# Second x, third scales, table products and index adds moved in a fused decoder layer

**Profiler page.** The page is one execution under the profiler, slowest core; times in us unless marked ns, Lnnn a source line. Parts: engine busy times, 40 slices in busy tenths (PEclk is TensorE's granted clock), DMA queues, the critical chain, the costliest instruction groups (busy, mean ns, idle before and its releaser), DMA issues.

```text
span 457.1 us, 9065 instructions
## 1 busy us (share of the span) xinstructions
PE 421.5 (92%) x3127; PEld 394.9 (86%) x3127; DVE 341.2 (75%) x792; ACT 293.2 (64%) x760; POOL 250.7 (55%) x326
## 2 busy tenths in 40 slices
PE   5779999899999999999999999999999987999684
PEld 2768999799999999999989999989899986787473
DVE  1376946988887876778879878799889875675766
ACT  2275534577777679987778778778769764453421
POOL 5184423499988776877445463055575432724333
PEclk9998979999999999999999999999999998999869
DMA  4517899345565666001333341026423000000011
GB/s 137 138 52 230 190 132 239 94 87 111 115 108 118 139 176 210 2 1 47 94 95 114 113 106 27 1 70 102 122 66 93 2 1 0 1 1 0 2 47 46
DMA packets 41171, 39.21 MB, mean 86 GB/s; under 512 B 7165, under 2 KB 39645, under 8 KB 40669
## 3 DMA queue, kind: packets, MB, share of 16 engines
q1 hardware_dynamic: 38120, 36.62, 33.2%
q0 software_dynamic: 2624, 1.72, 2.3%
q10 hardware_dynamic: 380, 0.30, 0.2%
HBM read 35.39 MB, written 3.22 MB: 84 GB/s over the span
## 4 chain that ended last, share of the span: by engine, by line
PE 59%; DVE 15%; ACT 9%; POOL 8%; issue 7%; DMA 1%; ACTq 0%; POOLq 0%; DVEq 0%
PE qk_ps L658 5%; PE qk_ps L660 4%; PE qk_ps L659 4%; PE ptp L717 4%; PE out_ps L658 3%; PE score L658 3%; PE score L659 3%; PE score L660 3%; PE o_ps L658 3%; PE o_ps L660 3%; PE o_ps L659 3%; PE out_ps L660 3%; PE out_ps L659 3%; PE v_ps L658 2%; PE v_ps L659 2%
## 5 line engine op out<-in xcount | busy, mean ns | idle before, releaser
L516 POOL TENSOR_SCALAR prob<-prob,rinv 128x256 f32<-128x256 f32 x128 | 82.2, 678 | 114.5 <-DVE rinv L1315 114.4
L503 POOL TENSOR_TENSOR w_lo<-code,w_hi 128x512 fp32r<-128x512 f32 x55 | 79.8, 1453 | 29.8 <-ACT w_hi L1060 29.5
L658 PE MATMUL qk_ps<-xt_hi,w_hi 128*128 128x256 f32 x256 | 79.4, 310 | 6.7 <-DVE qk_lo L1321 3.0
L1321 DVE SCALAR_TENSOR_TENSOR qk_lo<-qk_ps,bias,qk_hi 128x256 fp32r<-128x256 f32 x128 | 55.8, 477 | 24.7 <-ACT qk_hi L1091 24.2
L660 PE MATMUL qk_ps<-xt_hi,w_lo 128*128 128x256 f32 x256 | 73.5, 287 | 0.0
L659 PE MATMUL qk_ps<-xt_lo,w_hi 128*128 128x256 f32 x256 | 73.4, 287 | 0.0
L1099 ACT ACTIVATE o_hi<-o_ps,bias 128x256 fp32r<-128x256 f32 x64 | 30.5, 477 | 58.2 <-PE o_ps L660 58.0
L1081 ACT ACTIVATE prob<-score,negmax 128x256 f32<-128x256 f32 x128 | 59.9, 478 | 7.6 <-DVE negmax L1333 7.4
L1091 ACT ACTIVATE qk_hi<-qk_ps,bias 128x256 fp32r<-128x256 f32 x128 | 54.0, 477 | 14.9 <-PE qk_ps L660 14.7
L658 PEld LDWEIGHTS qk_ps<-xt_hi,w_hi 128*128 128x128 f32 x256 | 49.8, 194 | 8.3 <-DVE qk_lo L1321 4.0
L1333 DVE TENSOR_REDUCE negmax<-score 128x2 f32<-128x512 f32 x64 | 43.6, 682 | 10.6 <-PE score L660 10.0
(11 more groups left out here) (302 smaller groups left out, 1288.2 us busy)
## 6 DMA issues: line engine op xcount, KB each, us to landing
code<-in_L_attn_wq_codes SPq DMA_DIRECT2D x14, 256.0 KB, 2.6
code<-in_L_attn_wv_codes SPq DMA_DIRECT2D x14, 256.0 KB, 2.6
code<-in_L_attn_wo_codes SPq DMA_DIRECT2D x14, 256.0 KB, 2.8
scal<-in_L_attn_wo_scales SPq DMA_DIRECT2D x56, 64.0 KB, 2.5
scal<-in_L_attn_wq_scales SPq DMA_DIRECT2D x52, 64.0 KB, 3.6
code<-in_L_attn_wk_codes SPq DMA_DIRECT2D x13, 256.0 KB, 2.7
scal<-in_L_attn_wk_scales SPq DMA_DIRECT2D x52, 64.0 KB, 3.7
scal<-in_L_attn_wv_scales SPq DMA_DIRECT2D x52, 64.0 KB, 3.4
```

The costliest lines, as they stand in the source:

```text
L503: pool.tensor_tensor(weights(c, w_lo_sb), code[c % STAGES][:, :], weights(c, w_hi_sb).bitcast(F32), ALU.subtract).then_inc(w_lo["pool"], 1)
L516: pool.tensor_scalar(prob[n % 2][:, q, :], prob[n % 2][:, q, :], rinv[n % 2][:, q:q + 1], 1.0, ALU.mult, ALU.mult).then_inc(prob_made, 1)
L658: pe.matmul(dst, lh, rh, start=start, stop=False)
L1321: dve.scalar_tensor_tensor(qk_lo[n % 2][:, m, :], qk_ps[:, m, :], bias[:, at:at + 1], qk_hi[n % 2][:, m, :].bitcast(F32), ALU.add, ALU.sub ...
```

**Timings so far.**

| | before |
|---|---|
| median of 3 runs | 460.72 us (459.81 to 461.65) |
| the profiled execution | 458.85 us, its span 457.1 us |
| PE busy | 421.5 us, 92% |
| DVE busy | 341.2 us, 75% |
| ACT busy | 293.2 us, 64% |
| POOL busy | 250.7 us, 55% |
| mean granted clock of PE | 0.972 |

**Reference program.**

```python
# B, S, D = 4, 256, 256; 16 heads of 128; 8 experts, 64 atoms, 2048 indices
w = codes * jnp.repeat(scales, 32, axis=0)           # for q, k, v and o
q, k, v = x @ wq + bq, x @ wk + bk, x @ wv + bv
attn = softmax(q @ k.T / sqrt(128))                  # by head
x = layernorm(x + (attn @ v) @ wo + bo)
# a SmoothQuant int8 gate/up/down layer with the weights of this batch entry
x = layernorm(x + expert(x, gate_up_weight, down_weight))
# feed-forward: a sparse weight table by expert, routed to the top 2
deltas = softmax(expert_atom_weights) @ atoms        # 8 x 64 @ 64 x 2048
weighted = deltas * sigmoid(importance)
rows, cols = mask_idx // 256, mask_idx % 256         # indices may be equal
vals = einsum('tk,tks->ts', rw, weighted[top_idx])
contrib = segment_sum((x[:, cols] * vals).T, rows, num_segments=256)
x = layernorm(x + x @ W.T + contrib.T)
```

**Modification.** The second x is turned, and split in high and low parts, one step earlier (step -2 instead of -1). The spread, scaling and splitting of the third group of codes (group 2) move from ahead of the first step into step -2. Group 5 is prepared a step earlier. The bias adds on GpSimd go a step later and behind the weight halves. PE gets 6 turns of the identity before the first x and 5 after it, into a bank that nothing reads yet. The 16 products with the atoms and the 16 sums over equal indices go in twos in 8 slots, not in fours in 4; the sums begin ten slots later (44, not 34), the index adds twelve slots later (63, not 51) and come every 5 slots, not 6. The load of the table and its splitting go one slot later.

```diff
--- before.py
+++ after.py
@@ -62,7 +62,7 @@
 
 def prep_step(c):
 
-    return FIRST - 1 if c < 3 else max(c - 5, -1) if c < 8 else c - 6 if c < 32 else c if c < 44 else c + 4
+    return FIRST - 1 if c < 3 else max(c - 6, -1) if c < 6 else c - 5 if c < 8 else c - 6 if c < 32 else c if c < 44 else c + 4
 
 
 def low_step(c):
@@ -124,12 +124,12 @@
 STATS3_AT, RSTD3_AT, NORM3_AT = behind((80, 82, 102, 110), (81, 83, 103, 111), (88, 89, 106, 114))
 STORE = 1
 
-IDX_TURN, MIX_TURN, ATOMS_MM, SAME_MM = 15, 20, 24, 34
+IDX_TURN, MIX_TURN, ATOMS_MM, SAME_MM = 15, 20, 24, 44
 ZERO_AT, FFN_IN = 12, 24
 WT_AT = [100, 108]
-SCATTER_AT = 51
-RAW_AT = 144
-WALL_AT = 157
+SCATTER_AT, SCATTER_BY = 63, 5
+RAW_AT = 145
+WALL_AT = 158
 
 
 def program(nc, a, out):
@@ -590,7 +590,7 @@
                                                  ident[:, :], ALU.add)
                     ins.then_inc(i_added, 1)
                 for t in range(NS_TILES):
-                    if s == SCATTER_AT + PER * t:
+                    if s == SCATTER_AT + SCATTER_BY * t:
                         scatter(t)
                 for m in range(CHUNKS * KT):
                     if s == WALL_AT + 4 * m + 2:
@@ -625,18 +625,15 @@
                         power(2 + g, [t // 2])
 
             lower(0)
-            lower(2)
             for n in range(FIRST, STEPS + 1):
+                if n == FIRST + 1:
+                    lower(2)
                 for c in range(8, NG):
                     if low_step(c) == n and lowered_by(c) == "pool":
                         lower(c)
                 tail(PER * n)
                 if 0 <= n + 1 < STEPS:
                     normalise(n + 1)
-                if n == -1:
-                    add_bias(0)
-                if n == 0:
-                    add_bias(1)
                 tail(PER * n + 1)
                 tail(PER * n + 2)
                 tail(PER * n + 3)
@@ -644,6 +641,8 @@
                 for c in groups_at(n):
                     if c < 8 and lowered_by(c) == "pool":
                         lower(c)
+                if n in (0, 1):
+                    add_bias(n)
                 if n == 1:
                     pool.dma_start(idx_row[:, :], a["L0_ffn_mask_idx"].rearrange("(a n) -> a n", a=1)
                                    .broadcast_to([P, NS])).then_inc(rows_in, 16)
@@ -940,19 +939,19 @@
                     pe.wait_ge(mix_made, 1)
                     pe.wait_ge(gates_exp, 1)
                     pe.transpose(link_ps[0:ATOMS, 0:EXPERTS], mix, ident[0:EXPERTS, 0:EXPERTS]).then_inc(mix_turned, 1)
-                for quarter in range(4):
-                    if s == ATOMS_MM + quarter:
-                        if quarter == 0:
+                for part8 in range(8):
+                    if s == ATOMS_MM + part8:
+                        if part8 == 0:
                             pe.wait_ge(atoms_in, 16)
                             pe.wait_ge(mix_read, 1)
-                        for t in range(4 * quarter, 4 * quarter + 4):
+                        for t in range(2 * part8, 2 * part8 + 2):
                             last = pe.matmul(link_ps[:, t * EXPERTS:(t + 1) * EXPERTS], atoms_sb[:, t * P:(t + 1) * P],
                                              mix_t, start=True, stop=True)
                         last.then_inc(deltas_made, 1)
-                    if s == SAME_MM + quarter:
-                        if quarter == 0:
+                    if s == SAME_MM + part8:
+                        if part8 == 0:
                             pe.wait_ge(scaled_made, 1)
-                        for t in range(4 * quarter, 4 * quarter + 4):
+                        for t in range(2 * part8, 2 * part8 + 2):
                             last = pe.matmul(link_ps[:, t * EXPERTS:(t + 1) * EXPERTS], same[:, t, :],
                                              scaled[:, t * EXPERTS:(t + 1) * EXPERTS], start=True, stop=True)
                         last.then_inc(sums_made, 1)
@@ -1003,17 +1002,25 @@
                         if s == FFN_AT[g][f]:
                             chunk(g, f)
 
+            def keep_busy(times):
+
+                for _ in range(times):
+                    pe.transpose(flat(v_ps)[:, 0:P], ident[:, :], ident[:, :])
+
             pe.wait_ge(consts, 2)
+            keep_busy(6)
             turn_x(0, flat(score))
+            keep_busy(5)
             pe.wait_ge(blocks_made, 3)
             pe.wait_ge(blocks_in, 16 * STAGES)
-            for c in range(STAGES):
+            for c in range(2):
                 pe.matmul(first_banks[c], blocks, block_rows[:, c, :], start=True, stop=True).then_inc(spread_first, 1)
             pe.wait_ge(b_in, 48)
             pe.transpose(o_bank[:, 0:3 * HEADS], brow, ident[0:3 * HEADS, 0:3 * HEADS]).then_inc(bias_turned, 1)
             pe.wait_ge(consts, CONSTS)
             for n in range(FIRST, STEPS + 1):
-                if n == -1:
+                if n == FIRST + 1:
+                    pe.matmul(first_banks[2], blocks, block_rows[:, 2, :], start=True, stop=True).then_inc(spread_first, 1)
                     turn_x(1, flat(ptp))
                 if 0 <= n < STEPS:
                     turn_probs(n)
@@ -1248,10 +1255,10 @@
             act.activation(bias[:, 0:HEADS], o_bank[:, 0:HEADS], ACT.Copy, scale=SCALE)
             act.copy(bias[:, HEADS:], o_bank[:, HEADS:3 * HEADS]).then_inc(bias_ready, 1)
             act.wait_ge(bias_ready, 1)
-            high(2)
             for n in range(FIRST, STEPS + 1):
-                if n == -1:
+                if n == FIRST + 1:
                     high_x(1, flat(ptp))
+                    high(2)
                 if 0 <= n < STEPS:
                     high_probs(n)
                 tail(PER * n)
@@ -1503,11 +1510,11 @@
                         then(dve.tensor_tensor(same[:, tiles, :],
                                                idx_row[:, :].rearrange("p (t s) -> p t s", t=NS_TILES)[:, tiles, :],
                                                idx_f[:, tiles].unsqueeze(2).broadcast_to([P, 8, P]), ALU.is_equal))
-                if s == ATOMS_MM + 6:
-                    dve.wait_ge(deltas_made, 4)
+                if s == ATOMS_MM + 10:
+                    dve.wait_ge(deltas_made, 8)
                     dve.tensor_tensor(scaled[:, :], link_ps[:, 0:P], gates[:, :], ALU.mult).then_inc(scaled_made, 1)
-                if s == SAME_MM + 5:
-                    dve.wait_ge(sums_made, 4)
+                if s == SAME_MM + 9:
+                    dve.wait_ge(sums_made, 8)
                     dve.tensor_copy(summed[:, :], link_ps[:, 0:P]).then_inc(summed_made, 1)
                 for half, at in ((0, SAME_MM + 6), (1, SAME_MM + 10)):
                     if s == at:
@@ -1602,10 +1609,10 @@
             make(0)
             make(1)
             lower(1)
-            make(2)
             dve.wait_ge(bias_ready, 1)
             for n in range(FIRST, STEPS + 1):
-                if n == -1:
+                if n == FIRST + 1:
+                    make(2)
                     low_x(1, flat(ptp))
                 if 0 <= n < STEPS:
                     low_probs(n)
```

**Outcome.** Slower: a run takes 3.1% more time than it did.

The changed kernel took 475.81 us (470.49 to 476.18, 4 runs) against 460.26 us (458.6 to 461.65, 4 runs) before: 15.5 us slower, a ratio of 1.0312 with the interval 1.0231 to 1.0394. The forecast was 456.3 us. The profiled execution took 476.18 us, its span 474.4 us.

What follows compares the result with a forecast made beforehand. The tensor engine was taken to bound the kernel nearly everywhere past the start, so only its idle and low-clock time could be won: 2 + 1 + 3.4 - 2 = 4.4 us less, 456.3 us, range 452.5 to 459.5 us.

Steps and rivals of the forecast that it cites:

- a cost of GpSimd's time: GpSimd's 16 indirect adds, every 5 slots not 6, 1.6 us each among weight halves, delay the probabilities: 2 us lost.
- The way named as the strongest to the other side: Denser adds make GpSimd the bound: five extra-dense places, 8 us less 6.4 us won, about 462.5 us; slower given 0.06.
- the gains of the start: At the kernel's start: 2 us of tensor engine waits won, and another 1 us from a fuller clock.
- 2 us of waits: At the start, second x turned earlier and bias add behind weight halves: 2 us won of 3.2 us of waits.
- the turns of the identity with the steadier clock: Identity turns and work between first projections bring full clock sooner; with the stretch after the 1.85 us wait, 1 us.
- the third group frees its buffer later: Third group of codes scaled later, so its buffer and the sixth group's load come free later; no size given.
- The clock behind the products: From 58 to 66 us, after the table product's bursts: two products a slot keep the clock up, 3.4 us won.

Runs made afterwards that it cites:

- The start alone: The changed kernel with products, sums, index adds and table load where they were before, against the kernel before: 457.66 us, ratio 1.0016 (0.9996 to 1.0036).

**Why the prediction was wrong.**

**The main cause: the index adds at 5 slots.** The changed kernel took 475.81 us against 460.26 us. With the adds every 5 slots and nothing else but the table load one slot later, the kernel took 466.96 us against 457.26 us, 9.7 us more. The changed kernel with the adds back at 6 slots, each behind the normalisation of its step, took 462.57 us, 1.12% over before where it had been 3.12% over. The prediction had this as a cost of GpSimd's time, 2 us. The term was mis-sized because it counted only the 1.6 us that an add keeps the engine busy. What counts is the chain from one add to the next: GpSimd waits for the landing of the last add before it issues another, and before the change that took 3.0 to 5.4 us, 4.1 us in the median, from the start of the issue. A step takes 4.75 us in that stretch, so 5 slots are 3.96 us, less than the median landing. And 5 does not divide into 6: steps 13 and 18 hold two adds, and three adds (slots 78, 108 and 138) fall ahead of the normalisation that PE waits for. The waits for landings grew from 2.4 us to 14.3 us over the 16 adds. PE's waits for probabilities between 100 us and the end of the adds went from none to 10.1 us. With those three adds moved behind the normalisation and the 5 slots kept, the kernel took 465.73 us against 457.38 us, 1.76% over, so the place ahead of the normalisation and the pitch both have a share; how large each is stays rough. The row on GpSimd from 92 to 150 us, on which the prediction rests, had already put 1.6 us of its idle time to landings.

The way named as the strongest to the other side, GpSimd as the bound at about 462.5 us, had the right engine and the wrong mechanism. GpSimd did not run out of time: it was busy 249.5 us after and 250.7 us before. It stood idle for landings. That way priced five issues at 1.6 us and no landing, and the forecast gave a slower kernel a chance of 6%.

The Trainium skill, page "DMA: Bandwidth & Descriptors", section "Anatomy of one DMA — SWDGE (gpsimd) path", gives each such DMA a fixed cost of about 2 us for any size. It says that this is mostly the receipt of the last write. The trace agrees that the bytes are not what costs, as an add moves 128 rows of 8 floats, 4 KB. But the adds took 3.0 to 5.4 us before, from the start of the issue to the landing, so the measured number decides.

**The second cause: a lead that ran into the fill.** The prediction added the gains of the start (3 us) and of the products (3.4 us) as if what is won at 60 us were won at the end. By step 6 the trace was 5.4 us ahead, of which 1.8 us was only the sums moved to later steps, and then PE waited 8.09 us ahead of step 7 and ran at 0.50 of its clock behind it. The scales of group 11 were behind the 2 MB zero fill of the table. The fill was now issued 4.4 us earlier, among other loads, and landed 25.2 us later instead of 19.5 us, so those scales were used 2.1 us later than before. With the adds at 6 slots and the fill in four parts the kernel took 455.17 us against 457.38 us, 0.55% under before by the ratio, where with the fill in one piece it had been 1.12% over. That shows the fill as the cause of this wait. It also shows that some of the gains were real, as PE had no wait from 46 to 82 us in the kernel before that an earlier load could have ended. The prediction looked at no load at all, though the profile before had DVE waiting 3.80 us for these scales, and the DMA share at 0.99 to 1.17 between 54 and 70 us.

The Trainium skill, same page, section "Issuing engines are not separate DMA queues", says that the DMAs of all engines run on the same 16 DMA engines and interleave. Fill and scales are both issued by SyncE here, so for several issuing engines no run shows it. What the traces show is that the fill holds up what is issued behind it: with the fill issued early, the wait of DVE moved from the scales of group 11 to those of group 6 (8.2 us), the first load behind it.

**The start was right in kind, not in value.** Moving the second x, the third group and the bias adds was to win 2 us of waits, and the turns of the identity with the steadier clock 1 us. The waits of 1.40 us for the second x and of 1.85 us for the weight half both went. PE's 256-column matmuls reached their full pace, one every 0.12 us instead of every 0.21 us, at about 16 us instead of 21.5 us; that is read from the pace, since the granted clock of the rows is 1.00 for both kernels from 14 to 22 us. New waits took their place: 1.09 us for the first probabilities, for which GpSimd itself had stood idle 3.85 us until VectorE had the row sums, and 1.92 us behind the late scales of group 5. Those scales were issued 3.7 us later than before (19.84 for 16.14 us), because the third group frees its buffer later, which the prediction had named. After that second wait the clock was at 0.84 and 0.74 between 26 and 34 us. The start alone took 457.66 us against 457.26 us, the same within the interval.

**The clock behind the products was right, its worth less so.** With the products in fours, the clock in the two stretches from 58 to 66 us was 0.64 and 0.51 in the kernel before, and 0.50 and 0.70 with the start alone. In twos it was 1.00 and 1.00. The lead grew by 3.0 us between steps 4 and 6, but 1.8 us of that is the moved sums, so its nearness to the forecast 3.4 us is luck. An estimate from two traces: at step 9, when all sums are done, the kernel with the fill in four is 5.9 us ahead of the one with the start alone. Of that it had 1.4 us at step 4, and 2.1 us are waits of PE for probabilities that only the other had. That leaves 2.4 us for the products. No run had the products in twos alone.

**What to carry to other kernels.**

Where an engine waits in its own order for a DMA's landing, the pitch of such DMAs has to be longer than the time from the start of one issue to its landing, and should be a whole number of steps, so that each falls behind the work that others wait for. Before adding up gains on the busiest engine, look for the next load that lands late in the same stretch: a lead is worth only what the slack of that load allows. A large DMA that nobody wants soon is better cut in parts between the loads that are wanted.

**What the runs showed of the hardware.**

- The 2 MB fill from SBUF took 18.9 to 25.2 us to land in the seven traces that have it in one piece, so near 111 GB/s at best (2.10 MB in 18.9 us), at a DMA share of about 1, while the stretch from 42 to 46 us moved 360 GB/s before and 320 GB/s after at the same share. The reason was not looked into. Each quarter of it landed 5.1 to 8.4 us after its issue.
- An indirect add of 4 KB took 3.0 to 5.4 us from the start of its issue to its landing before, and up to 5.9 us after. GpSimd was busy 1.6 us of that.
- Bursts of matmuls of 8 columns, about 1 us of every 1.9 us, were followed by the half clock though PE was counted busy throughout: 0.64 and 0.51. The same products in bursts half as long, 0.6 us of every 1.4 us, left it at 1.00 in four of five traces with them. The fifth, with the early fill, had the low clock there too, for a reason that stays open.
- The four bursts of sums in the kernel before, also of 8 columns, about 1 us of every 1.6 to 2.0 us, were not followed by the low clock: it was 1.00 from 66 to 82 us. So the length of the bursts alone does not settle it.
